# Context in rows of 2 KB, a first ScalarE copy, and another order of weight tiles in a gated cross-attention kernel

**Profiler page.** The page is one execution under the profiler, slowest core; times in us unless marked ns, Lnnn a source line. Parts: engine busy times, 40 slices in busy tenths (PEclk is TensorE's granted clock), DMA queues, the critical chain, the costliest instruction groups (busy, mean ns, idle before and its releaser), DMA issues.

```text
span 275.4 us, 4424 instructions; the slowest of 8 cores (263.1 to 275.4 us)
## 1 busy us (share of the span) xinstructions
PE 248.0 (90%) x1445; PEld 188.6 (68%) x1445; DVE 164.9 (60%) x254; ACT 94.7 (34%) x136; POOL 38.4 (14%) x33
## 2 busy tenths in 40 slices
PE   2657996999999999999999999999994989879993
PEld 2516973799868999986489846566551538769882
DVE  2537421769959999997988977462331135454433
ACT  0324203463227462433762154451242340013210
POOL 5200030210011121221202110200000000440110
PEclk9956999999999999999999999999999799975899
DMA  6868778996678884527899477683589922000022
GB/s 178 279 208 261 185 246 283 252 280 239 154 193 268 177 281 154 155 92 209 245 271 322 145 211 238 218 228 99 183 275 323 282 83 76 1 4 0 0 76 76
DMA packets 16101, 51.30 MB, mean 186 GB/s; under 512 B 3104, under 2 KB 3488, under 8 KB 16032
## 3 DMA queue, kind: packets, MB, share of 16 engines
q1 hardware_dynamic: 15936, 50.96, 60.8%
q10 hardware_dynamic: 144, 0.07, 0.1%
HBM read 49.97 MB, written 1.05 MB: 185 GB/s over the span
## 4 chain that ended last, share of the span: by engine, by line
PE 80%; DMA 13%; DVE 3%; issue 1%; SPq 1%; ACT 1%; POOL 0%; DVEq 0%; ACTq 0%; POOLq 0%
PE bank L557 13%; DMA w_raw<-in_weights 13%; PE bank L558 12%; PE bank L559 12%; PE bank L663 10%; PE bank L682 5%; PE bank L683 5%; PE bank L686 5%; PE bank L598 4%; PE bank L746 3%; PE bank L747 3%; PE bank L640 2%; PE bank L649 1%; PE bank L707 1%; DVE w_lo L947 1%
## 5 line engine op out<-in xcount | busy, mean ns | idle before, releaser
L557 PE MATMUL bank<-x_hi,w_hi 128*128 128x256 f32 x256 | 74.8, 292 | 4.7 <-DVE w_lo L947 4.6
L558 PE MATMUL bank<-x_lo,w_hi 128*128 128x256 f32 x256 | 73.0, 285 | 0.0
L559 PE MATMUL bank<-x_hi,w_lo 128*128 128x256 f32 x256 | 72.9, 285 | 0.0
L557 PEld LDWEIGHTS bank<-x_hi,w_hi 128*128 128x128 f32 x256 | 49.6, 194 | 14.1 <-issue 14.0
L947 DVE TENSOR_TENSOR w_lo<-w_raw,w_hi 128x1024 fp32r<-128x1024 f32 x32 | 42.0, 1322 | 18.1 <-ACT w_hi L773 17.9
L558 PEld LDWEIGHTS bank<-x_lo,w_hi 128*128 128x128 f32 x256 | 49.7, 194 | 0.1
L559 PEld LDWEIGHTS bank<-x_hi,w_lo 128*128 128x128 f32 x256 | 49.6, 194 | 0.0
L773 ACT CAST w_hi<-w_raw 128x1024 fp32r<-128x1024 f32 x32 | 33.4, 1048 | 43.7 <-DMA w_raw<-in_weights 34.2
L1054 DVE TENSOR_TENSOR vw_lo<-bank,vw_hi 128x512 fp32r<-128x512 f32 x32 | 21.5, 685 | 33.2 <-ACT vw_hi L842 33.2
L909 POOL TENSOR_TENSOR q_lo<-by_cos,q_hi 128x512 fp32r<-128x512 f32 x16 | 22.6, 1414 | 129.1 <-ACT q_hi L822 129.1
L663 PE MATMUL bank<-w_raw,values 128*64 128x512 f32 x128 | 33.1, 616 | 4.9 <-DMA w_raw<-in_weights 4.9
(11 more groups left out here) (100 smaller groups left out, 280.3 us busy)
## 6 DMA issues: line engine op xcount, KB each, us to landing
w_raw<-in_weights SPq DMA_DIRECT2D x88, 512.0 KB, 6.4
rows<-in_x SPq DMA_DIRECT2D x2, 512.0 KB, 4.9
x<-in_x SPq DMA_DIRECT2D x2, 512.0 KB, 7.5
out_y<-w_raw SPq DMA_DIRECT2D x4, 256.0 KB, 2.2
w_raw<-in_bias SPq DMA_DIRECT2D x1, 512.0 KB, 3.3
rows<-in_scales SPq DMA_DIRECT2D x1, 384.0 KB, 9.5
context<-in_ctx_t SPq DMA_DIRECT2D x1, 256.0 KB, 12.8
cos_sin_q<-in_cos_sin_q SPq DMA_DIRECT2D x1, 256.0 KB, 5.6
```

Of the source, the lines that this page charges most:

```text
L557: pe.matmul(acc, hi, rhs_hi, start=first, stop=False)
L558: pe.matmul(acc, hi, rhs_lo, start=False, stop=False)
L559: return pe.matmul(acc, lo, rhs_hi, start=False, stop=last)
```

**Starting point.**

| what | value |
|---|---|
| time, median of 3 runs (lowest to highest) | 276.88 us (275.22 to 277.71) |
| the profiled execution: its time, span of its slowest core (core 0) | 276.76 us, 275.4 us |
| spans of the eight cores | 263.1 to 275.4 us |
| busy on core 0: PE, DVE, ACT, POOL | 248.0, 164.9, 94.7, 38.4 us |
| PE busy on core 0 from 0 to 22 us, from 22 to 40, from 40 to 50 | 9.48, 17.72, 7.83 us |
| PE busy on core 0 from 50 to 200 us | 149.75 us |
| PE busy on core 0 from 200 to 226 us, from 226 to 245, from 245 to 276 | 21.08, 16.14, 25.97 us |
| granted clock in the same stretches (1.00 is full speed) | 0.84, 0.91, 1.00; 1.00; 0.93, 0.97, 0.78 |
| DVE starts on the first and second tile of x | 5.17 and 7.48 us |

**Task.**

```python
q = (layernorm(x) @ wq)                 # 1024 -> 32 heads x 128
k, v = ctx @ wk, ctx @ wv               # 1024 -> 8 heads x 128, each used by 4 query heads
q, k = rope(q), rope(k)
attn = softmax(q @ k.T / sqrt(128) + mask)
x = x + tanh(g_xattn) * ((attn @ v) @ wo)
routing = softmax(layernorm(x) @ gate_w.T)
y = layernorm(x) * (routing @ in_scale) @ sign(weight).T * (routing @ out_scale) + bias
return x + tanh(g_ffn) * y
```

**Patch.** The context is laid out by partition on the host, so that each of the 128 partitions reads one row of 2 KB. ACT gets one copy of 128 x 1 elements ahead of all other work, which waits for a constant written by GpSimd. `ORDER_OF_WORK` is another text, computed with other constants, so steps and weight tiles come in another order.

```diff
-    W0.19 X0 X1 k0 v0 q0.0 v1 q0.1 q1.0 q1.1 k1 q2.0 k2 k3 k4 k5 q2.1 k6 q3.0 k7 q3.1 q4.0 KF v2 q4.1 q5.0 q5.1 q6.0 v3 v4 v5 S0 v6 U0 q6.1
-    S1 q7.0 U1 v7 q7.1 T0 q8.0 q8.1 q9.0 S2 q9.1 q10.0 T1 q10.1 U2 VF q11.0 q11.1 S3 o0.0 T2 q12.0 o0.1 U3 o1.0 q12.1 S4 o1.1 o2.0 T3 o2.1
...
-    o11.0 o11.1 o12.0 PV0.9 PV0.10 s4 PV0.11 o12.1 s5 o13.0 PV1.8 PV1.9 o13.1 s6 o14.0 o14.1 o15.0 PV0.12 o15.1 PV0.13 PV0.14 PV0.15 PV1.10
-    PV1.11 PV1.12 PV1.13 PV1.14 PV1.15 Y0 s7 L0 R0 Y1 I0 O0 L1 F0.0.0 R1 F0.0.1 I1 F0.1.0 O1 F0.1.1 F1.0.0 F1.0.1 F1.1.0 F1.1.1
+    W0.19 X0 X1 k0 k1 q0.0 q0.1 k2 q1.0 q1.1 k3 k4 q2.0 k5 k6 q2.1 k7 q3.0 KF q3.1 q4.0 v0 v1 q4.1 S0 q5.0 v2 q5.1 v3 q6.0 U0 v4 q6.1 S1 v5
+    v6 v7 T0 U1 q7.0 q7.1 S2 q8.0 q8.1 T1 U2 q9.0 q9.1 S3 q10.0 U3 T2 q10.1 q11.0 VF q11.1 S4 o0.0 T3 o0.1 q12.0 U4 q12.1 S5 q13.0 o1.0 o1.1
...
+    PV0.8 PV0.9 PV0.10 o12.1 o13.0 s2 PV0.11 o13.1 s3 PV0.12 o14.0 o14.1 PV1.8 PV1.9 o15.0 PV0.13 o15.1 PV1.10 PV1.11 s4 PV0.14 PV0.15
+    PV1.12 s5 PV1.13 PV1.14 PV1.15 Y0 L0 R0 Y1 I0 O0 L1 F0.0.0 R1 F0.0.1 I1 F0.1.0 s6 F0.1.1 F1.0.0 O1 F1.0.1 F1.1.0 F1.1.1 s7
...
-LOAD_US, LANDING_US = 1.75, 2.0
+LOAD_US, LANDING_US = 2.0, 2.0
...
-    for name, us in ((("x_in", 0), 2.4), (("x_in", 1), LOAD_US), (("ctx_in",), 1.5)):
+    for name, us in ((("x_in", 0), 3.0), (("x_in", 1), LOAD_US), (("ctx_in",), 1.0)):
...
-        return LANDING_US if one == "sp" else SIGNAL_US
+        return LANDING_US if one == "sp" else 0.35 if one == "pe" else SIGNAL_US
...
-        sp.dma_start(context[:], a["ctx_t"].rearrange("(k p) s -> p k s", p=P)).then_inc(ctx_in, 16)
+        sp.dma_start(context[:], a["ctx_t"]).then_inc(ctx_in, 16)
...
         act.dma_start(ident[:], a["ident"]).then_inc(ident_in, 16)
+        act.wait_ge(constants_ready, 1)
+        nc.scalar.copy(table_loader[:], minus_half[:])
...
-        mine = constants(core) | {"x": n(x)[batch, own], "ctx_t": n(ctx_4096)[batch].T, ...
+        mine = constants(core) | {"x": n(x)[batch, own], "ctx_t": n(ctx_4096)[batch].T.reshape(KT, P, SK).transpose(1, 0, 2), ...
```

More of the change, by code:

```diff
@@ L55 @@
 ORDER_OF_WORK = """
-    W0.19 X0 X1 k0 v0 q0.0 v1 q0.1 q1.0 q1.1 k1 q2.0 k2 k3 k4 k5 q2.1 k6 q3.0 k7 q3.1 q4.0 KF v2 q4.1 q5.0 q5.1 q6.0 v3 v4 v5 S0 v6 U0 q6.1
-    S1 q7.0 U1 v7 q7.1 T0 q8.0 q8.1 q9.0 S2 q9.1 q10.0 T1 q10.1 U2 VF q11.0 q11.1 S3 o0.0 T2 q12.0 o0.1 U3 o1.0 q12.1 S4 o1.1 o2.0 T3 o2.1
-    U4 o3.0 q13.0 o3.1 S5 T4 q13.1 q14.0 q14.1 U5 q15.0 q15.1 o4.0 o4.1 S6 T5 o5.0 U6 PV0.0 o5.1 S7 o6.0 T6 s0 o6.1 U7 PV0.1 PV0.2 PV0.3
-    o7.0 s1 T7 o7.1 PV0.4 PV1.0 PV1.1 PV0.5 s2 o8.0 PV0.6 PV1.2 PV1.3 o8.1 PV0.7 PV1.4 PV0.8 o9.0 o9.1 s3 o10.0 PV1.5 PV1.6 PV1.7 o10.1
-    o11.0 o11.1 o12.0 PV0.9 PV0.10 s4 PV0.11 o12.1 s5 o13.0 PV1.8 PV1.9 o13.1 s6 o14.0 o14.1 o15.0 PV0.12 o15.1 PV0.13 PV0.14 PV0.15 PV1.10
-    PV1.11 PV1.12 PV1.13 PV1.14 PV1.15 Y0 s7 L0 R0 Y1 I0 O0 L1 F0.0.0 R1 F0.0.1 I1 F0.1.0 O1 F0.1.1 F1.0.0 F1.0.1 F1.1.0 F1.1.1
+    W0.19 X0 X1 k0 k1 q0.0 q0.1 k2 q1.0 q1.1 k3 k4 q2.0 k5 k6 q2.1 k7 q3.0 KF q3.1 q4.0 v0 v1 q4.1 S0 q5.0 v2 q5.1 v3 q6.0 U0 v4 q6.1 S1 v5
+    v6 v7 T0 U1 q7.0 q7.1 S2 q8.0 q8.1 T1 U2 q9.0 q9.1 S3 q10.0 U3 T2 q10.1 q11.0 VF q11.1 S4 o0.0 T3 o0.1 q12.0 U4 q12.1 S5 q13.0 o1.0 o1.1
+    q13.1 T4 q14.0 U5 o2.0 q14.1 o2.1 S6 q15.0 o3.0 q15.1 T5 o3.1 U6 o4.0 o4.1 PV0.0 S7 o5.0 U7 T6 o5.1 o6.0 o6.1 o7.0 PV0.1 T7 PV0.2 PV0.3
+    PV0.4 PV1.0 PV1.1 PV1.2 o7.1 s0 o8.0 PV1.3 o8.1 o9.0 o9.1 PV0.5 PV0.6 o10.0 PV1.4 PV0.7 o10.1 PV1.5 o11.0 o11.1 s1 o12.0 PV1.6 PV1.7
+    PV0.8 PV0.9 PV0.10 o12.1 o13.0 s2 PV0.11 o13.1 s3 PV0.12 o14.0 o14.1 PV1.8 PV1.9 o15.0 PV0.13 o15.1 PV1.10 PV1.11 s4 PV0.14 PV0.15
+    PV1.12 s5 PV1.13 PV1.14 PV1.15 Y0 L0 R0 Y1 I0 O0 L1 F0.0.0 R1 F0.0.1 I1 F0.1.0 s6 F0.1.1 F1.0.0 O1 F1.0.1 F1.1.0 F1.1.1 s7
 """
@@ L77 @@
 SPLIT_AT = {step: n for n, step in enumerate(SPLITS)}
-PE_US = {"W": 0.107, "X": 0.9, "q": 2.57, "k": 0.86, "v": 0.86, "KF": 1.75, "VF": 0.9, "S": 1.3, "U": 0.45, "T": 0.45, "o": 0.86, "s": 0.0, "PV": 1.28,
+PE_US = {"W": 0.107, "X": 0.9, "q": 2.62, "k": 0.87, "v": 0.87, "KF": 1.75, "VF": 0.9, "S": 1.3, "U": 0.45, "T": 0.45, "o": 0.87, "s": 0.0, "PV": 1.28,
          "Y": 0.9, "L": 1.6, "R": 0.15, "I": 0.85, "O": 0.6, "F": 1.71}
@@ L334, in build @@
     minus_half = sb("minus_half", [P, 1])
+    table_loader = sb("table_loader", [P, 1])
     rstd = sb("rstd", [P, NT])
@@ L1199 @@
         batch, own = core // PER_BATCH, slice(core % PER_BATCH * T, (core % PER_BATCH + 1) * T)
-        mine = constants(core) | {"x": n(x)[batch, own], "ctx_t": n(ctx_4096)[batch].T, "mask_t": np.tile(n(mask_BxSxS2_ff0)[batch, own].T, (2, 1))}
+        mine = constants(core) | {"x": n(x)[batch, own], "ctx_t": n(ctx_4096)[batch].T.reshape(KT, P, SK).transpose(1, 0, 2), "mask_t": np.tile(n(mask_BxSxS2_ff0)[batch, own].T, (2, 1))}
         in_maps.append({f"in_{name}": np.ascontiguousarray(value) for name, value in (shared | mine).items()})
```

**Outcome.** The kernel now needs 3.0% less time.

| | before | after |
|---|---|---|
| time, median of 4 runs (lowest to highest) | 276.82 us (275.22 to 277.71) | 267.94 us (266.87 to 268.07) |
| ratio to before, 95% interval | | 0.9697 (0.9655 to 0.9739) |
| profiled execution: time, span of its slowest core | 276.76, 275.4 us (core 0) | 266.87, 265.5 us (core 7) |
| first query product, mean of 8 cores | 21.6 us | 18.4 us |
| from there to the last product with the probabilities | 214.5 us | 207.3 us |

The three stretches are taken from the first and last start of the lines in question on each core. The kernel is 8.9 us faster.

What follows compares the result with a forecast made beforehand. TensorE was taken to bound the kernel, helped only where it waits, at the start and near the end of the weight stream. 276.9 - 6 - 2 + 1 gave about 270 us, stated as 269.5, range 264.5 to 274.5.

Steps and rivals of the forecast that it cites:

- Earlier start: At the kernel's start: context in 2 KB rows lands sooner, query products begin at about 16.3 us, a gain of 6 us.
- The first part: At the start: context's 256 KB takes some 1 us instead of roughly 7, so weights land about 6 us earlier.
- The second part: At the start: x_lo then decides, ending at about 14.6 us instead of 15.87; query products follow at about 16.3.
- low-clock products: At the start: a few low-clock query products may also go, hence 269.5 us rather than about 270.
- First copy: At the start: the early copy takes the 1.28 us table load out of x_lo's chain; without it, about 1 us less gain.
- Late waits: Near the end of the weight stream: three fewer sign tiles ahead of the last output tile take back about 2 us.
- the longest wait: In the kernel before: value products waited 4.9 us on weights, 3.5 of it in one piece near 222 us.
- Giving back: After the start: work starting 6 us earlier asks for weights earlier, which gives back about 1 us.
- the same work: At the kernel's end: the tail is the same work, with no term in the sum.

**Why the prediction came close, and where its steps were wrong.**

The time, 267.94 us, lies in the forecast range of 264.5 to 274.5, close to the 269.5 that was forecast. The main cause of the measured outcome is the new order of steps: alone it took the kernel to 0.9817 of its time before (0.9745 to 0.9888), some 5 us. The layout of the context alone took it to 0.9885 (0.9818 to 0.9952), some 3 to 3.5 us. The two add up to the whole. The prediction had them the other way round, 6 us for the start, about 1 of it from the copy, and 2 for the order. By these intervals the order is worth at least 3.1 us, and the layout at most 5.0, the very edge of what was forecast for it. So the sum came out near by luck: one term was too large and another too small.

- **Earlier start, forecast 6 us.** The prediction had the context and the weights behind it land some 6 us sooner, and then the end of x_lo, the low part of the transposed x, decide. The first part held, and its size was off. On the slowest cores the context landed at 8.5 us instead of 14.8, as forecast, and the query products began 5.1 us sooner (22.28 and 17.14 us). In the mean of the eight cores the context landed 4.6 us sooner (14.0 and 9.4), the first query tile 3.2 us sooner (18.8 and 15.6), and the query products began 3.2 us sooner; with the layout alone it was 2.7. The second part failed: x_lo, forecast to end at 14.6 us, ended at 14.71, but the query products waited for the split of their tile, which landed only just before 14.41, and began 2.4 us behind x_lo. The low-clock products that the forecast hoped to lose were still there, with a granted clock of 0.72 from 16 to 22 us on the slowest core. The cores differ: on one, VectorE could begin on the first x tile at 7.60 us instead of 4.94, the first query tile landed at 19.3, and its query products began at 22.1.
- **First copy, forecast about 1 us.** The table load of 1.28 us did move to 1.56 us, out of the way. Without the copy the kernel took 268.82 us, a ratio of 0.9755 (0.9685 to 0.9825): that cannot be told from the kernel with it. In the mean of the cores of one execution, x_lo ended 1.2 us later without it and the query products began only 0.1 us later, as x_lo is not what they wait for. On "ScalarE: Activation LUTs", in the section "What ACT_TABLE_LOAD costs", the Trainium skill has some 1.28 us for the load and 1.38 us more for a drain, at every switch to another set of tables. The trace before agrees on the 1.28 us. A drain does not show there: the engine had been idle for 11.41 us, and the first copy starts right behind the load, at 12.70.
- **Late waits, forecast 2 us back because three fewer sign tiles stand ahead of the last output tile.** This step failed, in its reason and in its size. With the sign tiles put back to their old places the kernel took 264.85 us (0.9643, 0.9589 to 0.9696), no slower than with them late, and the stretch from the last query matmul to the last output tile, the output stage, stayed at 62.7 us. What shortens that stage by 5.3 us is for the larger part how the products with the probabilities are spread among the output tiles. With that placing alone, and the tile order of before, the kernel took 272.07 us (0.9891, 0.9851 to 0.9932), the output stage fell to 65.1 us without any wait for weights, and the stretch from the first query product to the last product with the probabilities fell by 4.7 of the order's 6.9 us; the rest of the order's gain was not isolated. Output tiles used in a run free their buffers in a burst; then a tile needed soon stands behind 1.5 MB on the queue. With products between them the buffers come free sooner and TensorE has something to do until the tile lands.

  The prediction also put the longest wait near 222 us; its 3.5 us end at 212.56. The size was too small for a second reason: a wait can be followed by work at the lower clock. On core 0 the granted clock from 210 to 226 us was 0.89 before, and on core 7 after 1.00, so the price was more than the 4.9 us that core 0 waited. It is not always so. With the layout alone, in the old order, four cores waited 3.0 to 4.0 us in that stage and kept a granted clock of 1.00; less the waits the stage took them 62.5 to 62.6 us. The other four, with 0.95 to 0.97, took 63.4 to 64.6 us, so the lower clock cost them 0.8 to 2.1 us on top of their waits.
- **Giving back, forecast 1 us from asking for weights sooner.** This did not show: the stretch from the first to the last query matmul did not get longer (133.9 us before, 133.4 after). The stretch behind the last product did, from 34.9 to 36.3 us in the mean, where the prediction had the same work. Most of that is how many cores were at which clock: before, four cores took 32.7 to 33.4 us there at a granted clock of 0.86 to 0.92, and four 36.2 to 37.1 at 0.78 to 0.81; after, two took 33.5 and six 36.7 to 37.6. Within either group it grew by 0.4 to 0.5 us, and one execution of each kernel does not show that the change moved cores between the groups. One gap did grow: from the start of the last product to that of the first transpose of the new rows it is 0.2 us before and 0.9 after. Four products instead of six now follow the last one of the first half of the rows, so less work covers its layer norm. With the placing alone, which has the same four, the gap was 0.5 us, and also with the sign tiles put back; so the later sign tiles are behind the other 0.4 us.

**What to carry to other kernels.**

When weights stream through a few buffers, a wait on a tile is not cured only by what stands ahead of it on the queue; look also at how the steps that free the buffers are spaced, and put long independent work between them. An engine's fixed order can take a gain back: reading x later removed 4.4 us from the output stage and nothing from the time; 2.9 us came back behind it, where ACT waited for a sign tile ahead of the copy that TensorE needed. Price a removed wait with the low-clock work behind it where the trace shows such work, and judge a start by all cores, not by the slowest alone.

**What the runs showed of the hardware that was not expected.**

The 256-byte pieces slowed the queue little; above all they delayed landings. From 7 to 11 and from 11 to 15 us before, core 0's queue moved 281 and 259 GB/s, but between the second tile of x, at 7.4 us, and 15 us only the context is seen to land. Weights behind it were moved meanwhile and landed late: the first three at 16.1, 17.4 and 19.5 us, and at 10.8, 12.1 and 14.3 on core 7 after. There the queue moved 301 and 315 GB/s. "DMA: Bandwidth & Descriptors" of the Trainium skill, in its Specifications, sets 512 B as the least transfer for line rate. The traces agree in direction, with 270 GB/s in place of 308 over these 8 us and 276 in place of 293 in the mean of the eight cores, but the time to landing went from 12.8 to 6.5 us. So a row of landing times shows what a row of bandwidth hides. The two stretches, first on core 0 before, then on core 7 after (columns as in the stretches above):

```profile
7.00:11.00 4.00, 2.84 (x20) 2.63 (x19) 2.83 (x7) 0.00 (x0) 1.57 (x2) 1.00 0.91 281
11.00:15.00 4.00, 1.38 (x11) 0.94 (x9) 2.05 (x4) 3.34 (x5) 0.00 (x0) 1.00 0.79 259
```

```profile
7.00:11.00 4.00, 2.68 (x19) 2.47 (x18) 2.81 (x6) 0.00 (x0) 1.53 (x2) 1.00 0.93 301
11.00:15.00 4.00, 3.24 (x19) 1.41 (x17) 3.00 (x5) 2.74 (x5) 0.00 (x0) 1.00 0.99 315
```
